# Softmax attention: rows of one dimension adjacent in DRAM, five score banks for two heads, and another order of work

### What does this kernel compute?

```python
x = x + attn_a(layernorm(x))     # elu+1 attention: running sums, and 4 memories
x = x + ffn(layernorm(x))        # ternary weights, 256 -> 1024 -> 256, relu
x = x + attn_b(layernorm(x))     # the block below
x = x + ffn(layernorm(x))

# attn_b, for each of 16 sequences
q, k, v = W_Q x, W_K x, W_V x    # [512, 16 heads, 16]
q, k = rope(q), rope(k)          # pairs (even, odd) turned by cos, sin
scores = (q k^T) / 4, causal
out = softmax(scores) v
return out @ W_O
```

### Which lines change?

The DRAM rows of lane 2's q and k are ordered [dimension, head] in place of [head, dimension], so that the 8 heads of a half lie next to each other for one dimension: a partition of the stack is one run of 8 KB. The columns of the weights and the cosine and sine tables are reordered to match (the tables by copies in DRAM at the start). A half is stored with two transfers in place of four and loaded with six in place of eight. Two adjacent heads share five banks in place of six in each pass; the two 256-wide row maxima of a pair become one reduction. All numbers of MARKS are new (two lines of it are shown).

```diff
-OUTS = dict(v=2, vh=2, sh=4, sl=4, bounced=128, wo=2, xres=2)
+OUTS = dict(v=2, vh=2, sh=4, sl=4, bounced=64, wo=2, xres=2)
...
-    NORM, **OUTS, pr=4, xs=8, t1=4, t2=4, y=4, s1=48, mx=64, nh=4, nl=4, nm=4, nmt=4, mrow=128, s2=48, pexp=48,
+    NORM, **OUTS, pr=4, xs=8, t1=4, t2=4, y=4, s1=40, mx=56, nh=4, nl=4, nm=4, nmt=4, mrow=128, s2=40, pexp=48,
     pv=4, ev=4, tp=4, prec=4, tb=4, ot=2, oh=2, ol=2,
...
-LANDED = {1: 2 * 4 * 2 * 16, 2: 2 * 4 * 16}
+LANDED = {1: 2 * 4 * 2 * 16, 2: 6 * 16}
...
     2: {
         "sync": {
-            "PB": [18.1, 28.9],
-            "N": [45.3, 60.5, 74.5, 90.5],
+            "PB": [22.7, 33.1],
+            "N": [45.6, 58.5, 76.7, 91.6],
...
-            "N": [30.3, 34.2, 35.3, 37.4, 42, 45.7, 48.8, 54.6, 59.1, 62.2, 67.3, 70.2, 72.9, 75.8, 81.5, 86],
+            "N": [35.8, 37.4, 39.4, 41, 42, 45.3, 50.3, 52.7, 55.6, 61.1, 65.7, 68.4, 71.2, 77.2, 83.1, 86.5],
...
-S1_TILES = [[0, 2], [1], [3]]
-S1_DONE = [2, 3, 4]
-Q_AT = {0: 0, 2: P, 1: 0, 3: 0}
-
-S2_TILES = [[0], [1, 3], [2]]
-S2_COL = [0, 512, 1024]
-S2_W = [512, 512, 256]
-KT_AT = {0: 0, 1: 512, 3: 512 + 384, 2: 1024}
+def s1_tiles(h):
+
+    a = h - 1
+    if h % 2 == 0:
+        return [[(h, 0, 0), (h, 2, P)], [(h, 3, 0)]]
+    return [[(a, 1, 0), (h, 1, 2 * P)], [(h, 0, 0), (h, 2, P)], [(h, 3, 0)]]
+
+
+def s1_done(h):
+    return [7 * (h // 2) + n for n in ((4, 6, 7) if h % 2 else (2, 3))]
+
+
+S2_COL = {0: 0, 1: 512, 3: 512 + 384, 2: 1024}
+PF = 1280
+
+
+def s2_tiles(h):
+
+    a = h - 1
+    if h % 2 == 0:
+        return [[(h, 0, 0)], [(h, 1, 0), (h, 3, 384)]]
+    return [[(a, 2, 0), (h, 2, 2 * P)], [(h, 0, 0)], [(h, 1, 0), (h, 3, 384)]]
+
+
+def s2_exps(h):
+
+    a = h - 1
+    if h % 2 == 0:
+        return [(0, h, 0, 0, 512), (1, h, 0, 512, 512)]
+    return [(0, a, 0, 1024, 256), (0, h, 2 * P, 1024, 256), (1, h, 0, 0, 512), (2, h, 0, 512, 512)]
+
+
+def s2_done(h):
+    return [6 * (h // 2) + n for n in ((4, 5, 6) if h % 2 else (1, 2))]
+
+
+def banks_before(h):
+    return 5 * (h // 2) + 2 * (h % 2)
...
-            jobs += [(("S1", n, k), "mx", NT * n + S1_DONE[k]) for k in range(3)]
+            jobs += [(("S1", n, k), "mx", done) for k, done in enumerate(s1_done(n))]
...
-            jobs += [(("S2", n - LAG, k), "pexp", 3 * (n - LAG) + k + 1) for k in range(3)]
+            jobs += [(("S2", n - LAG, k), "pexp", done) for k, done in enumerate(s2_done(n - LAG))]
...
+        by_head = nc.dram_tensor("by_head", (KH, 2, P, 2, S), F16, kind="Internal").ap()
+        by_dim = nc.dram_tensor("by_dim", (KH, 2, 2, P, S), F16, kind="Internal").ap()
+        tables = nc.dram_tensor("tables", (2, 2, PAIR, S), F32, kind="Internal").ap()
...
+            for n, of in enumerate((cos, sin)):
+                for r in range(2):
+                    sp.dma_start(tables[n, r].rearrange("(m h) s -> m h s", h=HH8),
+                                 of.rearrange("(h m r) s -> r m h s", r=2, h=HH8)[r]).then_inc(t_in, 16)
...
-            for table, of in ((cost, cos), (sint, sin)):
+            sp.wait_ge(t_in, 64)
+            for n, table in enumerate((cost, sint)):
                 for r in range(2):
-                    sp.dma_start(table[r * PAIR:(r + 1) * PAIR, :],
-                                 of.rearrange("(n r) s -> r n s", r=2)[r]).then_inc(c_in, 16)
+                    sp.dma_start(table[r * PAIR:(r + 1) * PAIR, :], tables[n, r]).then_inc(c_in, 16)
...
                 for part, src in enumerate((L.sth, L.stl)):
-                    for r in range(2):
-                        rows = slice(r * PAIR, (r + 1) * PAIR)
-                        to = L.scratch[half, part]
-                        to = to[rows] if L is L1 else to.rearrange("(n r) w s -> r n w s", r=2)[r]
-                        sp.dma_start(to, src[rows, 2 * half:2 * half + 2, :]).then_inc(s["bounced"], 16)
-
-                sp.wait_ge(s["bounced"], due(L, "bounced", t, 64 * (half + 1)))
+                    to = by_head[half, part] if L is L1 else by_dim[half, :, part].rearrange("w p s -> p w s")
+                    sp.dma_start(to, src[:, 2 * half:2 * half + 2, :]).then_inc(s["bounced"], 16)
+
+                sp.wait_ge(s["bounced"], due(L, "bounced", t, 32 * (half + 1)))
                 heads = slice(half * HH8, (half + 1) * HH8)
                 pairs = slice(half * HH8 // 2, (half + 1) * HH8 // 2)
+                if L is L2:
+                    for k in range(2):
+                        sp.dma_start(L.kst[2 * k * D:2 * (k + 1) * D, heads, :].rearrange("p h s -> p (h s)"),
+                                     by_dim[half, 1].rearrange("a (d h) s -> (a d) (h s)", h=HH8)
+                                     ).then_inc(L.landed[half], 16)
+                        for j in range(2):
+                            row = (2 * k + j) * D
+                            sp.dma_start(L.qst[row:row + D, heads, :].rearrange("p h s -> p (h s)"),
+                                         by_dim[half, 0, k].rearrange("(d h) s -> d (h s)", h=HH8)
+                                         ).then_inc(L.landed[half], 16)
+                    return
                 for k, (q_part, k_part) in enumerate(((0, 0), (0, 1), (1, 0), (1, 1))):
                     for dst, part, which in ((L.qst, q_part, 0), (L.kst, k_part, 1)):
-                        rows = L.scratch[half, part, :, which, :]
-                        if L is L2:
-                            sp.dma_start(dst[k * D:(k + 1) * D, heads, :],
-                                         rows.rearrange("(h d) s -> d h s", d=D)).then_inc(L.landed[half], 16)
-                            continue
+                        rows = by_head[half, part, :, which, :]
...
-                        for k in range(3):
-                            act.wait_ge(s["s2"], due(L2, "s2", t, 3 * h + k + 1))
-                            A.activation(pf[h % SLOTS][:, S2_COL[k]:S2_COL[k] + S2_W[k]],
-                                         bank_of(L2, ("S2", h, k))[:, 0:S2_W[k]],
+                        for k, head, at, to, width in s2_exps(h):
+                            act.wait_ge(s["s2"], due(L2, "s2", t, banks_before(h) + k + 1))
+                            A.activation(pf[head % SLOTS][:, to:to + width], bank_of(L2, ("S2", h, k))[:, at:at + width],
                                          ACT.Exp, scale=D ** -0.5 / RS ** 2).then_inc(s["pexp"], 1)
...
-                    of = w_stage[mat // BQ][:, at:at + P].rearrange("p (n r) -> p r n", r=2)
-                    hi = wh[:, mat, row, col:col + P].rearrange("p (r n) -> p r n", r=2)
-                    lo = wl[:, mat, row, col:col + P].rearrange("p (r n) -> p r n", r=2)
-                    link(V.tensor_scalar(hi, of, WS, None, ALU.mult))
-                    link(V.scalar_tensor_tensor(lo, of, WS, hi, ALU.mult, ALU.subtract))
+                    for r in range(2):
+                        of = w_stage[mat // BQ][:, at:at + P].rearrange("p (h m r) -> p r m h", r=2, h=HH8)[:, r]
+                        to = slice(col + r * PAIR, col + (r + 1) * PAIR)
+                        hi = wh[:, mat, row, to].rearrange("p (m h) -> p m h", h=HH8)
+                        lo = wl[:, mat, row, to].rearrange("p (m h) -> p m h", h=HH8)
+                        link(V.tensor_scalar(hi, of, WS, None, ALU.mult))
+                        link(V.scalar_tensor_tensor(lo, of, WS, hi, ALU.mult, ALU.subtract))
...
-                        for k, tiles in enumerate(S1_TILES):
-                            dve.wait_ge(s["s1"], due(L2, "s1", t, 3 * n + k + 1))
-                            for i in tiles:
-                                g = NT * n + i
-                                V.tensor_reduce(mxs[:, g:g + 1],
-                                                bank_of(L2, ("S1", n, k))[:, Q_AT[i]:Q_AT[i] + (i + 1) * P],
+                        for k, tiles in enumerate(s1_tiles(n)):
+                            dve.wait_ge(s["s1"], due(L2, "s1", t, banks_before(n) + k + 1))
+                            bank = bank_of(L2, ("S1", n, k))
+                            if n % 2 and k == 0:
+                                g = NT * (n - 1) + 1
+                                V.tensor_reduce(mxs[:, g:g + 2 * NT].rearrange("p (a n) -> p a n", a=2)[:, :, 0],
+                                                bank[:, :].rearrange("p (a s) -> p a s", a=2),
+                                                AX, ALU.max).then_inc(s["mx"], 1)
+                                continue
+                            for h, i, at in tiles:
+                                g = NT * h + i
+                                V.tensor_reduce(mxs[:, g:g + 1], bank[:, at:at + (i + 1) * P],
                                                 AX, ALU.max).then_inc(s["mx"], 1)
                         if n % NT == NT - 1:
 
                             q = n // NT
                             gs = slice(16 * q, 16 * q + 16)
-                            dve.wait_ge(s["mx"], due(L2, "mx", t, 16 * (q + 1)))
```

(128 more changed lines are left out.)

### What did one profiled run look like?

One profiled execution on the slowest core, in us unless ns is written; L12 is line 12 of the kernel. 1 busy time (PEld: TensorE's weight loads), 2 busy tenths in 40 slices (PEclk: granted clock), 3 DMA queues, 4 the chain that ended last, 5 costly groups with the idle time before them and its releaser, 6 DMA issues. The chain is left out here.

```text
span 2382.7 us, 53440 instructions
## 1 busy us (share of the span) xinstructions
PE 1908.6 (80%) x18306; PEld 1211.5 (51%) x18306; DVE 1604.3 (67%) x3874; ACT 1359.5 (57%) x2694; POOL 1140.0 (48%) x978
## 2 busy tenths in 40 slices
PE   0556798979888897979888797988889797888876
PEld 0334455545555554545555454555555455555443
DVE  6545776768676676868677685867667686866352
ACT  0324465756566575755666575655657575564644
POOL 0326355563635555472645546363555536363222
PEclk9668898989999998999999898999999899999999
DMA  3201414233050424224051423305142421404040
GB/s 92 54 21 42 75 42 63 64 55 73 13 93 24 63 64 63 64 30 91 8 90 38 63 64 53 74 11 90 29 63 64 63 64 25 91 13 63 1 63 10
DMA packets 125081, 126.63 MB, mean 53 GB/s; under 512 B 22800, under 2 KB 107920, under 8 KB 124816
## 3 DMA queue, kind: packets, MB, share of 16 engines
q1 hardware_dynamic: 116368, 114.58, 26.0%
q10 hardware_dynamic: 8448, 8.39, 1.1%
HBM read 80.43 MB, written 41.94 MB: 51 GB/s over the span
## 5 line engine op out<-in xcount | busy, mean ns | idle before, releaser
L1256 DVE TENSOR_REDUCE mxs<-bank 128x1 f32<-128x128 f32 (+3 forms) x1024 | 427.6, 480 | 167.2 <-PE bank L1549 166.5
L897 ACT ACTIVATE place<-bank 128x512 f32<-128x512 f32 (+1 forms) x768 | 348.7, 530 | 104.6 <-PE bank L1563 103.4
L659 POOL TENSOR_TENSOR place<-am,place 128x512 f16<-128x512 f32 x256 | 291.2, 1159 | 206.9 <-ACT place L803 206.9
L649 POOL TENSOR_TENSOR place<-place 128x512 f16<-128x512 f32 x256 | 300.6, 1182 | 139.9 <-ACT place L791 135.2
L1547 PE MATMUL bank<-kst,qst 96*128 96x128 f16 (+3 forms) x1024 | 258.3, 315 | 86.6 <-DMA kst<-scratch 62.9
L1408 PE MATMUL bank<-w2q,place 128*128 128x256 f16 x2048 | 248.4, 274 | 1.8 <-POOL place L649 1.0
L634 POOL TENSOR_TENSOR rstd<-ve,halfc 128x4 f32<-128x4 f32 x64 | 64.8, 1012 | 385.2 <-DVE ve L1031 385.2
L1561 PE MATMUL bank<-qst,kst 128*128 128x512 f16 (+3 forms) x1024 | 229.5, 301 | 14.9 <-DVE mxs L1256 6.7
L788 ACT ACTIVATE place<-bank,b1c 128x512 f32<-128x512 f32 x256 | 175.3, 685 | 108.4 <-PE bank L1395 88.9
L1549 PE MATMUL bank<-mask_qk,identb 128*128 128x128 bf16 x1024 | 223.2, 227 | 0.0
L687 POOL TENSOR_TENSOR place<-place 128x512 f16<-128x512 f32 x64 | 82.9, 1299 | 281.1 <-ACT place L827 260.0
(11 more groups left out here) (162 smaller groups left out, 4000.5 us busy)
## 6 DMA issues: line engine op xcount, KB each, us to landing
scratch<-place SPq DMA_DIRECT2D x256, 128.0 KB, 2.4
qst<-scratch SPq DMA_DIRECT2D x256, 64.0 KB, 2.3
kst<-scratch SPq DMA_DIRECT2D x256, 64.0 KB, 2.3
qst<-scratch SPq DMA_DIRECT2D x128, 128.0 KB, 5.2
kst<-scratch SPq DMA_DIRECT2D x128, 128.0 KB, 5.8
xa<-x SPq DMA_DIRECT2D x16, 512.0 KB, 7.5
out<-xg ACTq DMA_DIRECT2D x16, 512.0 KB, 3.2
qst<-nmt SPq DMA_DIRECT2D x128, 4.0 KB, 1.8
```

The costliest lines, as they stand in the source:

```text
L649: G.tensor_tensor(L.hl[:, m, :], L.hf[:, m % 2, :], L.hh[:, m, :], ALU.subtract).then_inc(s["hl"], 1)
L659: G.tensor_tensor(alp[:, n % 2, k, :], am[:, k, :], ahp[:, n % 2, k, :], ALU.subtract).then_inc(s["al"], 1)
L897: A.activation(pf[h % SLOTS][:, S2_COL[k]:S2_COL[k] + S2_W[k]], bank_of(L2, ("S2", h, k))[:, 0:S2_W[k]], ACT.Exp, scale=D ** -0.5 / RS ** ...
L1256: V.tensor_reduce(mxs[:, g:g + 1], bank_of(L2, ("S1", n, k))[:, Q_AT[i]:Q_AT[i] + (i + 1) * P], AX, ALU.max).then_inc(s["mx"], 1)
```

### How fast was the old version?

| | |
|---|---|
| time, median of 3 runs | 2393.15 us (2391.18 to 2405.67) |
| the profiled execution, time and span | 2384.41 us, span 2382.7 us |
| PE, PEld busy over the span | 1908.6 us (80%), 1211.5 us (51%) |
| DVE, ACT, POOL busy over the span | 1604.3 us (67%), 1359.5 us (57%), 1140.0 us (48%) |
| per 150 us between 600 and 1950 us: PE, DVE, ACT, POOL busy | 127.68, 107.63, 92.10, 77.75 us |
| granted clock of PE in those stretches | 0.92 to 0.95 |
| loads of lane 2's stacks, 128 KB each, from issue to landing | 5.2 us (qst), 5.8 us (kst) |
| loads of lane 1's stacks, 64 KB each, from issue to landing | 2.3 us |

### Did it help?

Change in run time: -3.7%.

The kernel after takes 2307.39 us (median; 2302.59 to 2309.67) against 2392.27 us, a ratio of 0.963 with a 95% interval of 0.9592 to 0.9668: 85 us less. The prediction had 2360 us with a range of 2308 to 2405; the result lies just under it.

A forecast was written before the change was run, and what follows sets the result against it. TensorE was taken to bound the kernel. From 2393 us: 28 off for stack landings in the loop, 6 at the end, 4 for banks and reductions, plus 5 of setup, order 0, gives 2360 us; 8 in 10 between 2308 and 2405.

The forecast's parts named there:

- TensorE bounds the loop, and the gain comes from its waits: Steady state: TensorE busy 127.7 of every 150 us, about 20 us of waits in a 135 us turn; all matmuls stay.
- The landing of the stacks gives 28 us in the loop: TensorE's wait for the stacks the softmax scores read: 2 of 3.9 us a turn go, 28 us in 14 turns.
- Three us off each of the two landings at the end: Stack landings in the chain near the end, 7.66 and 7.80 us: about 3 us off each, 6 us in all.
- One reduction fewer and five banks in place of six are worth at most 4 us: Waits on the maxima, only 0.9 us a turn: the gain is at most that, some 4 us in all.
- The new order: unknown sign, counted 0, 30 us either way: Reordering all engines moves other waits, the longest on the masked products (47.5 us); sign unknown, counted 0, 30 us either way.
- The setup costs 5 us: Setup: 16 more linked VectorE operations and four table copies ahead of the weights cost 5 us together.
- The way to a slower kernel: First attention's dependent work too close: masked-products wait 4.75 to about 8 us a turn, about 2435 us; slower by over 1%: 0.16.

### Why the prediction missed, and what the 85 us are made of

The main cause of the miss: the forecast took 33 us off and the change took 85, and what is over comes from the two parts that it had put at next to nothing. The new order of work, counted as 0, gave 28 us, and the sharing of five banks by two heads, bounded at 4 us, gave 39. Added to the kernel before one by one, all four kernels with a stall of VectorE at the loop's start (the last part of this section tells of it):

| kernel | time | step |
|---|---|---|
| before | 2393 to 2396 us | |
| new order alone | 2365.1 us | -28 |
| and five banks for two heads | 2326.5 us | -39 |
| and the DRAM layout (the kernel after) | 2307.4 us | -19 |

The kernel before moved by 3 us between the rounds in which these were measured, so a step is no better known than that. In the last step the stall grows too, so the layout itself is worth about 27 us there: PE's wait on the masked products is 41.8 us in nine turns ahead of that step and 48.8 us behind it, and a move of the loop by 8 instructions, to where the kernel after has it, cost the kernel before 8 us.

Four other kernels lack the stall, and there the same parts, in another order, give other steps:

| kernel | time | step |
|---|---|---|
| before, with 16 tiny operations in the setup | 2358.9 us | |
| the DRAM layout in its place | 2302.3 us | -57 |
| and the new order | 2316.2 us | +14 |
| and five banks for two heads (the kernel after with 8 such operations) | 2264.3 us | -52 |

So no part has a price of its own. The layout and the new order both take away the wait on the stacks' landing, and the first to come gets it. The new order and the shared banks need each other: on top of the layout the order cost 14 us with three banks for a head and gave 42 us with the shared ones (2349.3 to 2307.4 us, both with the stall). Under the old order the shared banks gave nothing: they took the layout alone from 2302.3 to 2349.3 us and brought the stall with them, and the stall at that place costs 45.5 us by itself (the kernel before with 8 and with 16 tiny operations, 2404.4 and 2358.9 us), so some 2 us of cost are left for the banks, an estimate.

Point by point:

- *TensorE bounds the loop, and the gain comes from its waits.* Right in kind. Between whole turns its waits fell from 19.5 to 14.8 us a turn and its busy time from 116.1 to 114.7 us; the turn went from 136.3 to 129.7 us, and 12 turns of that are the 79 us between the spans.
- *The landing of the stacks gives 28 us in the loop.* The wait did vanish: it was 3.8 us a turn and is 0. But 2 us a turn was too little, and it was counted as the layout's own, with the order left out. With the layout alone the wait was gone altogether, and without the stall the step took 57 us (a turn from 134.5 to 129.7 us, where the landing had cost 4.3), twice what was predicted. With the new order alone it was already down to 0.7 us a turn, and on top of order and banks the layout took 19 us off, about 27 without the move of the loop. That this is near the 29 that the forecast had for the whole layout (28 + 6 - 5) is luck: most of it is another wait, that on the transfer of the row of maxima (14.2 us in nine turns before that step, none after), against 6.6 us of the landing.
- *Three us off each of the two landings at the end, 6 in all.* They went from 7.66 to 6.51 and from 7.80 to 6.63 us, 2.3 in all. Loads of 8 KB runs are not much quicker from issue to landing: 5.5 us for 128 KB (5.2 before) and 4.6 us for 256 KB (5.8 for 128 KB before). More came of the whole trip, with two stores and six loads in place of four and eight: from the start of the last store to the landing of the last load it took 13.5 us before (2266.04 to 2279.51) and 11.4 us after (2187.14 to 2198.50).
- *One reduction fewer and five banks in place of six are worth at most 4 us.* This is the step that failed most, a term mis-sized by ten: with the new order it measured 39 us between kernels with the stall and 52 us (2316.2 to 2264.3) between kernels without it. The bound was read from the matmuls' row for the wait on the maxima alone, 0.9 us a turn. Most of the wait for a free bank stands on the rows of the weight loads, and names ScalarE as well. In the kernel before those rows of the scores have 16.9 us on the exponentials and 16.2 on the maxima in nine turns, 3.7 us a turn. Between the two kernels without the stall, sharing the banks took them from 28.9 and 13.6 us to 7.3 and 1.4, 3.8 us a turn, and the turn became 3.4 us shorter; another 11 us came off outside the 12 turns.
- *The new order: unknown sign, counted 0, 30 us either way.* It was -28 us alone, -42 us on top of layout and shared banks and +14 us on the layout without them, from well inside that margin on the one side to beyond it on the other. So 0 was no forecast of this term, and all of the 28 went into the miss. Its trade is seen in the waits of the kernel with the new order alone: the landing down from 3.8 to 0.7 us a turn, and the wait of the first attention's scores on its outputs' low parts from 2.4 to 0.5, against 1.7 us a turn that is new on the normalized rows and 1.1 us that is new ahead of those same scores, for nothing that the profile shows. With three banks for a head it also costs 10 to 15 us outside the 12 turns (747 to 757 us, and with the layout 742 to 757), which the shared banks take back.
- *The setup costs 5 us.* It cost 11.4 us up to the first normalization (VectorE starts on it at 67.5 us against 56.1): 7.5 us of later weights behind the table copies, 3.9 us for the split conversions. It does not show in the total, since what lies outside the 12 turns is 747 us in both kernels.
- *The way to a slower kernel: the wait on the masked products grows from 4.75 to 8 us a turn.* It grew to 5.4 only, and that growth is the stall's: with the stall away it is 2.1 us in both kernels.

What the prediction didn't see at all is worth as much as any part of the change: 2.6 to 2.8 us a turn in which VectorE waits at the start of the loop's body. Sixteen tiny operations in the setup of the kernel before took it to 2358.9 us, 37 us less, while eight left the stall and gave 2404.4 us; eight in the setup of the kernel after took it from 2307.4 to 2264.3 us. It also explains why the layout alone (2302.3 us) looked like the whole gain: its 16 extra VectorE instructions moved the loop to a place without the stall, and the shared banks, which take eight out, moved it back.

VectorE waits there for its own instructions. The DMA queues that carry instructions show it. On one of them, q14, the only one that changed when nothing but VectorE operations were added, 5 packets a turn run in the six kernels with the stall (in the kernel before the first of them lands during it), and none from 665 to 1880 us in the four without. What fixes the good places was not settled: the compiled programs had the stall with 544, 552 and 560 VectorE instructions ahead of the loop and not with 568, and only this border was seen. With 560 there is a second idle time of 0.65 us a turn just behind the first.

The Trainium skill, "Runtime: NRT & Kernel Launch", section "Instruction fetch mechanics", says that instructions are fetched in blocks of 256 and that a taken branch to a place outside the two blocks at hand stalls the engine until they are fetched. The traces agree with the place, at the jump back of a loop whose body holds 358 to 375 VectorE instructions, with the dependence on what lies ahead of it, and with the fetches on q14. In size they differ: the page's block is 16 KiB, as are the packets on the other such queue, q8 (1.77 MB in 108), while those on q14 are 8 KiB (0.37 MB in 45). No run here shows where the blocks begin.

TensorE's clock explains none of the difference between before and after: the granted clock inside the loop is 0.95 in both kernels, and each has 14 us a turn at 1.2 GHz (14.0 before, 13.7 after), the rest at 2.4 GHz. In the step of 57 us it may have a part that no run separates: there the time at 1.2 GHz went from 14.4 to 10.2 us a turn, and TensorE's busy time from 116.9 to 115.3 us.

### What carries over to other kernels?

Before pricing a change, look at the first instruction of each engine after the loop's jump back: an idle time there that names nothing can move with the number of instructions ahead of the loop, and then any edit, and any experiment that undoes one, carries it along. The rows of the DMA queues that carry instructions tell whether it is a fetch. A comparison of two parts of a change is only clean between kernels that both lack it, or have it at the same place. Nor is one path from before to after enough where parts take away the same wait or need each other. And read the waits of TensorE's weight loads beside those of its matmuls: most of the wait for a free bank shows on the former here, 3.7 us a turn against 0.9, and a bound taken from the latter alone was wrong by ten.

### What was not expected of the hardware?

- VectorE's stall of 2.6 to 2.8 us at the jump back of the loop, with 544, 552 or 560 of its instructions ahead and not with 568; TensorE paid 2.6 to 3.3 us a turn for it on the masked products.
- With the stall, 45 to 47 packets of 8 KiB on the instruction queue q14 in 1215 us of the loop; without it none.
- VectorE operations in the setup at 64 columns took 0.21 and 0.26 us against 0.23 and 0.29 us at 128.
- Loads with 8 KB runs: 128 KB landed in 5.5 us, against 5.2 to 5.8 us with 1 KB runs; 256 KB over twice the partitions landed in 4.6 us.
- The load of x, 512 KB, landed in 3.9 us after the change and in 7.5 us before, when it was issued beside the loads of the stacks; with the new order alone or the layout alone it took 3.9 us too.
